# Retrieval scores from two-part operands in three passes instead of fp32 products

### What does this kernel compute?

```python
# x is 8 x 512 x 256; attention, retrieval, attention and a ternary layer are added to x in turn.
# The retrieval (h = 8 heads, nk = 64 keys a side, kd = 128, TOPK = 8):
x = inputs.reshape(b * n, d)
mu = jnp.mean(x, axis=0)
var = jnp.mean(jnp.square(x - mu), axis=0)
xn = (x - mu) * jax.lax.rsqrt(var + BN_EPS) * gamma + beta
q = (xn @ w_q.T).reshape(b, n, 2, h, kd).transpose(2, 0, 1, 3, 4)
sim = jnp.einsum('pbnhd,hkpd->pbnhk', q, keys)
s, i = jax.lax.top_k(sim, k)
...
scores, pk = jax.lax.top_k(all_scores, k)       # over the 64 sums of both sides' best 8
idx = jnp.take_along_axis(all_idx, pk, axis=-1)
o = jnp.einsum('bnd,bnhkd->bnhk', inputs, key_in[idx])
o = jax.nn.gelu(o, approximate=False) * jax.nn.softmax(scores, axis=-1)
return jnp.einsum('bnhk,bnhkd->bnd', o, key_out[idx])
```

### What does the change do?

The weights for the scores are kept as a high and a low part. ScalarE copies the normalised x of a block to a rounded high part; GpSimd subtracts that to get a low part, ahead of its work on the low part of x. The scores take three products of parts in place of each fp32 product, and the first tile's wait for the low part. The weights' low part is made by VectorE at the start.

```diff
--- before.py
+++ after.py
@@ -522,7 +522,8 @@
         key_hi = sb("b_key_hi", [P, C, NV, P], F32R)
         key_lo = sb("b_key_lo", [P, C, NV, P], F32R)
         key_up, gated = cst["key_up"], cst["key_rows"]
-        score_w = sb("b_score_w", [P, C, 2 * H * K])
+        score_hi = sb("b_score_hi", [P, C, 2 * H * K], F32R)
+        score_lo = sb("b_score_lo", [P, C, 2 * H * K], F32R)
         hot_u = cst["hot_u"]
         hot_v = sb("b_hot_v", [P, HALF, NV], F16)
         weigh_v = [cst["weigh_v0"], sb("b_weigh_v1", [P, HALF, 2, 2, NV], F16)]
@@ -532,6 +533,7 @@
         x_hi = sb("b_x_hi", [P, C, R], F32R)
         x_lo = sb("b_x_lo", [P, C, R], F32R)
         x_norm = sb("b_x_norm", [P, C, R])
+        xn_hi, xn_lo = sb("b_xn_hi", [P, C, R], F32R), sb("b_xn_lo", [P, C, R], F32R)
         x_rows = sb("b_x_rows", [P, T, D])
         best = sb("b_best", [P, 2, H, TOP])
         best_at = sb("b_best_at", [P, 2, H, TOP], U32)
@@ -555,6 +557,7 @@
         s_tr, s_act, s_dve = sig("b_s_tr"), sig("b_s_act"), sig("b_s_dve")
         passed = sig("b_passed")
         raw_in, xn_ready = sig("b_raw_in", 16), sig("b_xn", 1, 1)
+        xnh_ready, xnl_ready = sig("b_xnh", 1), sig("b_xnl", 1)
         xh_ready, xl_ready = sig("b_xh", 1), sig("b_xl", 1, 1)
         sims_done, topk_read = sig("b_sims", 2, 2), sig("b_topk_read", 2, 1)
         topk_done, map_done, exp_done = sig("b_topk", 2), sig("b_map", 2), sig("b_exp", 2)
@@ -636,6 +639,11 @@
                         chain.link(last)
                 last.then_inc(map_done.sem, 1)
 
+            def split_norm_low(j):
+                pool.wait_ge(xnh_ready.sem, xnh_ready.at(j, 1))
+                pool.tensor_tensor(xn_lo[:, :, :], x_norm[:, :, :], xn_hi[:, :, :].bitcast(F32), ALU.subtract) \
+                    .then_inc(xnl_ready.sem, 1)
+
             def split_low(j):
                 pool.wait_ge(xh_ready.sem, xh_ready.at(j, 1))
                 pool.tensor_tensor(x_lo[:, :, :], x_raw[:, :, :], x_hi[:, :, :].bitcast(F32), ALU.subtract) \
@@ -645,11 +653,13 @@
                 chain = Chain(pool, pool_own.sem, j * (2 * POOL_TILE) + POOL_TILE)
                 place_picks(j, 1, chain)
                 if more:
+                    split_norm_low(j + 1)
                     split_low(j + 1)
                 if more:
                     place_picks(j + 1, 0, chain)
                 assert chain.n == (2 * POOL_TILE if more else POOL_TILE), chain.n
 
+            split_norm_low(0)
             split_low(0)
             place_picks(0, 0, Chain(pool, pool_own.sem))
             with pool.Fori(0, BLOCKS - 1) as i:
@@ -677,22 +687,23 @@
                     b = (6 + n % 4) % 8
                     if n >= 4:
                         pe.wait_ge(s_act.sem, 6 + n - 3)
-                        pe.wait_ge(s_dve.sem, n - 3)
+                        pe.wait_ge(s_dve.sem, 2 * C + n - 3)
                     for k in range(4):
                         last = pe.transpose(bank[b][:, k * P:(k + 1) * P], setup_rows[:, v + k, c * P:(c + 1) * P], ident[:, :])
                     last.then_inc(s_tr.sem, 1)
                     n += 1
             pe.wait_ge(s_act.sem, 6 + n)
-            pe.wait_ge(s_dve.sem, n)
+            pe.wait_ge(s_dve.sem, 2 * C + n)
 
             def scores(j, t):
                 if t == 0:
-                    pe.wait_ge(xn_ready.sem, xn_ready.at(j, 1))
+                    pe.wait_ge(xnl_ready.sem, xnl_ready.at(j, 1))
                 pe.wait_ge(topk_read.sem, topk_read.at(j, t + 1 - 1))
                 for a in range(2):
                     for c in range(C):
-                        last = pe.matmul(sim_b[a][:, :], x_norm[:, c, t * P:(t + 1) * P],
-                                         score_w[:, c, a * H * K:(a + 1) * H * K], start=(c == 0), stop=(c == C - 1))
+                        rows, cols = slice(t * P, (t + 1) * P), slice(a * H * K, (a + 1) * H * K)
+                        last = three_pass(pe, sim_b[a][:, :], xn_hi[:, c, rows], xn_lo[:, c, rows],
+                                          score_hi[:, c, cols], score_lo[:, c, cols], c == 0, c == C - 1)
                 last.then_inc(sims_done.sem, 1)
 
             def down(j, groups=range(NV // 2)):
@@ -772,7 +783,7 @@
             for a in range(2):
                 for c in range(C):
                     act.wait_ge(s_tr.sem, 2 + 2 * a + c + 1)
-                    act.activation(score_w[:, c, a * H * K:(a + 1) * H * K], bank[2 + 2 * a + c][:, :], ACT.Copy) \
+                    act.activation(score_hi[:, c, a * H * K:(a + 1) * H * K], bank[2 + 2 * a + c][:, :], ACT.Copy) \
                         .then_inc(s_act.sem, 1)
             n = 0
             for c in range(C):
@@ -790,6 +801,8 @@
                     last = act.activation(x_norm[:, c, :], x_raw[:, c, :], ACT.Identity,
                                           bias=bn[:, 1, c:c + 1], scale=bn[:, 0, c:c + 1])
                 last.then_inc(xn_ready.sem, 1)
+                act.wait_ge(xn_ready.sem, xn_ready.at(j, 1))
+                act.activation(xn_hi[:, :, :], x_norm[:, :, :], ACT.Copy).then_inc(xnh_ready.sem, 1)
 
             def split_high(j):
                 act.wait_ge(raw_in.sem, raw_in.at(j, 16))
@@ -825,6 +838,12 @@
 
         @block.vector
         def _(dve):
+            for a in range(2):
+                for c in range(C):
+                    dve.wait_ge(s_act.sem, 2 + 2 * a + c + 1)
+                    cols = slice(a * H * K, (a + 1) * H * K)
+                    dve.tensor_tensor(score_lo[:, c, cols], bank[2 + 2 * a + c][:, :], score_hi[:, c, cols].bitcast(F32), ALU.subtract) \
+                        .then_inc(s_dve.sem, 1)
             n = 0
             for c in range(C):
                 for v in range(0, NV, 4):
```

### Where does the old version spend its time?

The page is one execution under the profiler, slowest core; times in us unless marked ns, Lnnn a source line. Parts: engine busy times, 40 slices in busy tenths (PEclk is TensorE's granted clock), DMA queues, the critical chain, the costliest instruction groups (busy, mean ns, idle before and its releaser), DMA issues. The chain is left out here.

```text
span 2332.7 us, 42050 instructions
## 1 busy us (share of the span) xinstructions
PE 2080.3 (89%) x14854; PEld 1731.0 (74%) x14854; DVE 1752.0 (75%) x5180; ACT 749.6 (32%) x1431; POOL 429.0 (18%) x438
## 2 busy tenths in 40 slices
PE   5658999999999999999999996899899899889987
PEld 4447788888888889888888885666676666767675
DVE  5755887798788888888889885586685858676684
ACT  4434022112211222012211220454554545454452
POOL 4323133212331133113311331100000000000000
PEclk9877999999999999999999998999999999999999
DMA  5450000000000000000000001000000000000000
GB/s 162 165 180 12 8 7 13 13 7 7 13 13 9 8 10 13 13 7 7 13 13 7 7 10 64 18 2 27 0 27 0 27 16 11 27 0 27 0 19 10
DMA packets 51147, 57.97 MB, mean 25 GB/s; under 512 B 4001, under 2 KB 46241, under 8 KB 51105
## 3 DMA queue, kind: packets, MB, share of 16 engines
q1 hardware_dynamic: 48928, 53.23, 7.1%
q10 hardware_dynamic: 2176, 4.19, 0.5%
HBM read 40.64 MB, written 16.78 MB: 25 GB/s over the span
## 5 line engine op out<-in xcount | busy, mean ns | idle before, releaser
L740 PE MATMUL b_bank<-key_up,key_rows 128*128 128x256 f32 x2048 | 452.4, 380 | 0.0
L740 PEld LDWEIGHTS b_bank<-key_up,key_rows 128*128 128x128 f32 x2048 | 388.1, 191 | 58.0 <-issue 7.2
L731 PE MATMUL b_bank<-b_weigh_v,b_hot_u 128*128 128x64 f16 x4096 | 250.5, 252 | 53.3 <-DVE key_rows L944 51.0
L56 PE MATMUL b_bank<-b_x_hi,b_key_lo 128*128 128x256 f32 x1024 | 290.7, 284 | 0.0
L731 PEld LDWEIGHTS b_bank<-b_weigh_v,b_hot_u 128*128 128x128 f16 x4096 | 241.9, 127 | 61.0 <-DVE b_weigh_v L933 58.0
L57 PE MATMUL b_bank<-b_x_lo,b_key_hi 128*128 128x256 f32 x1024 | 285.9, 279 | 0.0
L58 PE MATMUL b_bank<-b_x_hi,b_key_hi 128*128 128x256 f32 x1024 | 285.5, 279 | 0.0
L805 ACT ACTIVATE key_rows<-b_bank 128x512 f32<-128x512 f32 x256 | 153.3, 599 | 289.6 <-PE b_bank L58 289.6
L1450 ACT ACTIVATE c_probs<-c_score,c_nmax 128x576 f32<-128x576 f32 x256 | 189.0, 740 | 175.4 <-DVE c_nmax L1562 171.1
L800 ACT ACTIVATE b_expo<-b_delta 128x64 f32<-128x64 f32 x32 | 8.2, 257 | 670.9 <-DVE b_coords L871 670.8
L1562 DVE TENSOR_REDUCE c_nmax<-c_score 128x1 f32<-128x576 f32 x256 | 188.0, 753 | 24.5 <-PE c_score L58 24.0
(11 more groups left out here) (220 smaller groups left out, 3759.6 us busy)
## 6 DMA issues: line engine op xcount, KB each, us to landing
a_xa<-in_x_dram SPq DMA_DIRECT2D x8, 512.0 KB, 3.5
a_xr<-in_x_dram SPq DMA_DIRECT2D x8, 512.0 KB, 4.8
key_rows<-in_L_ffn_key_in_dram SPq DMA_DIRECT2D x8, 512.0 KB, 4.8
key_up<-in_L_ffn_key_out_dram SPq DMA_DIRECT2D x8, 512.0 KB, 5.8
x_rows<-a_x SPq DMA_DIRECT2D x8, 512.0 KB, 3.5
x_norm_t<-a_xt ACTq DMA_DIRECT2D x8, 512.0 KB, 2.8
b_x_raw<-x_norm_t SPq DMA_DIRECT2D x16, 256.0 KB, 2.7
b_x_rows<-x_rows SPq DMA_DIRECT2D x16, 256.0 KB, 2.6
```

Of the source, the lines that this page charges most:

```text
L56: pe.matmul(out, w_lo, x_hi, start=start, stop=False)
L731: last = pe.matmul(o, hot_u[h][:, m, :], weigh_v[h][:, m, k, :, :], start=(k == 0), stop=(k == 1))
L740: last = pe.matmul(up_b[t][:, 0:D], gated[:, v, t * P:(t + 1) * P], key_up[:, v, :], start=(v == 0), stop=(v == NV - 1))
```

### What were the times without the change?

| | |
|---|---|
| time, median of three runs (lowest to highest) | 2332.93 us (2331.31 to 2334.82) |
| the profiled execution: its own time, its span | 2334.46 us, 2332.7 us |
| mean granted clock of TensorE | 0.971 of full speed |
| TensorE products busy | 2080.3 us, 89% of the span |
| VectorE busy | 1752.0 us, 75% |
| ScalarE busy | 749.6 us, 32% |
| GpSimd busy | 429.0 us, 18% |

### What did the forecast say?

In the retrieval, TensorE's and VectorE's chains were taken to bound the kernel in turns. Per block 1.1 - 0.5 - 0.1 = 0.5 us, plus 7 us over 15 blocks, gave 2339 us, range 2321 to 2346 us.

### Faster or slower?

New time over old: 1.0086, so slower.

| | before | after |
|---|---|---|
| time, median of four runs each (lowest to highest), us | 2332.48 (2331.31 to 2334.82) | 2352.77 (2352.57 to 2353.07) |
| ratio to before | | 1.0086, 95% interval 1.0068 to 1.0103 |
| span of the profiled execution, us | 2332.7 | 2351.3 |
| mean granted clock of TensorE | 0.971 | 0.966 |

The kernel became slower by 20.3 us. The page after: span and busy times of the engines, share of the span, instructions.

The account below looks back on a forecast made before the run.

Parts of the forecast that it names:

- one more GpSimd instruction among VectorE's fp16 multiplications: GpSimd's new subtraction, right behind `place_picks`, excludes VectorE there and lengthens its chain: plus 1.1 us a block.
- the sum: Per block, 1.1 us added less 0.5 and 0.1 us saved: 0.5 us, in 15 blocks plus 7 us.
- The saving: Shorter scores on TensorE: 0.5 us a block for the second tile, 0.1 us for the first, whose rest becomes waiting.
- The start: First scores wait some 2 us longer for the parts; both tiles' scores give about as much back.

### Why was the prediction wrong?

**What was right.** I had forecast that the change makes the kernel slower, by 7 us, since one more GpSimd instruction among VectorE's fp16 multiplications lengthens the chain on which TensorE waits, by more than the shorter scores give back. The runs bear this out. That one instruction is the main cause of the measured outcome, by VectorE's longer chain and by what TensorE's longer wait does to the clock: with GpSimd's subtraction moved behind VectorE's one-hot matrices the changed kernel took 2320.43 us instead of 2352.77 us, and the kernel before with nothing but such a subtraction added took 2357.38 instead of 2332.5 us. Four multiplications of two SBUF tensors took 3.68 us before and 4.79 us with the subtraction among them, while the gate (VectorE's multiplication of the gelus' results by the shares in PSUM) and a subtraction beside it kept their 4.40 and 1.27 us. The page "SBUF — State Buffer" of the Trainium skill ("Who interferes with whom") says that a `tensor_tensor` of VectorE with both inputs in SBUF contends with GpSimd's reads, by an exclusive lock, and that one with at most one input in SBUF does not contend outside the faster two-port modes. The trace agrees on both halves of it, by the four times just given.

**The step that failed: the sum had no term for the clock.** I added 1.1 us of VectorE's chain and took off 0.6 us, and let TensorE's longer wait count as that time alone. But in each block TensorE stands idle in the midst of the first tile's one-hot products, until VectorE has made the matrices and the first gate: 2.36 to 2.50 us in the kernel before, 3.57 us after. In some blocks the granted clock then falls to 1.2 GHz, and the 64 products behind the idle time take 5.36 instead of 3.73 us. That happened in 5 of the 15 blocks behind the first before the change, in 10 after it: 5 x 1.6 = 8 us. Filling the idle time with useless products of about its length took all of these slow groups away and brought the changed kernel to 2339.31 us and the kernel before to 2326.26 us; the loss by the change fell from 20.3 to 13.1 us. Of the 13 us by which the forecast of 7 us fell short, the clock's 8 us are the largest part. The slow groups could be read in the trace before: every third block had one. The block that the prediction was read from had none.

**Terms that were too small.** The chain grew by 1.45 us in the block looked at, not by 1.1: the subtraction takes 1.1 us (3.68 to 4.79), and another 0.4 us is one one-hot matrix that went from 2.28 to 2.69 us. With the subtraction out of the way, that matrix took 2.69 us too, so it is not the subtraction's doing. The timelines suggest the cause, which no run tested alone: as TensorE gets to the first picks sooner, VectorE's idle time ahead of its matrices falls from 3.35 to 2.62 us, and the matrix then lies beside one more of GpSimd's old instructions: the saving upstream moves a collision in.

**The saving was about right.** I had 0.5 us for the second tile and 0.1 us for the first. A block with the subtraction out of the way took 75.07 us, against 75.65 us before, 0.6 us less. That is a net figure, since the 0.4 us of the one-hot matrix are still in it. From the `up` products ahead of the second tile's scores to those behind them TensorE takes 743.98 - 730.75 = 13.23 us there and took 748.28 - 734.40 = 13.88 us before: 0.65 us less, against the 0.5 us forecast. The first tile's scores gave about the 0.1 us forecast (7.29 instead of 7.38 us from the gated products to the first `up` product), and TensorE waits 0.33 us for VectorE's picks behind them.

**The start was taken too lightly.** I had the longer wait for the first parts and the shorter first scores cancel. The first scores start at 203.75 us instead of 201.16 us, since TensorE waits 3.87 us for GpSimd's low part where it had waited 1.86 us. The granted clock behind this wait is 0.50, where the kernel before had 1.00, so that most of the first eight of the twelve products take 0.43 us each where the last ones take 0.23. The first one-hot products of the second block start at 322.97 us instead of 320.77 us: 2.2 us are lost by then.

**The sum, remade.** A block without a slow group takes 632.82 - 556.54 = 76.28 us after and 75.65 us before. There are 14 such distances between the second block's start and the last one's. So 0.63 x 14 = 9 us from the chain, 8 us from five more slow groups, and 2 us from the start make 19 us. The last block starts 1407.50 - 1388.16 = 19.3 us later; the spans differ by 18.6 us and the medians by 20.3 us. My range ended at 2346 us, for want of the clock's term above all, and of the start's.

### What carries over to other kernels?

Before giving an idle engine more work, see what its instructions fall beside: GpSimd was busy 18% of the span, yet each of its instructions that fell among VectorE's multiplications of two SBUF tensors cost VectorE 0.85 to 1.1 us in the blocks read here. Placed beside work that reads PSUM the same instruction was free, and the change a gain, 2320.43 against 2332.5 us. Where TensorE waits on a chain, look at the products behind the wait in all repetitions, not in one: a part of them may already run at the lower clock, and a longer wait adds both to the chain and to their number.

### What did the runs show of the hardware that was not expected?

The length of the idle time does not alone decide on the clock. In the changed kernel the same wait of 3.57 us is followed by a slow group in one block and not in another:

```profile
872.17 5.36 PE L742 MATMUL b_bank<-b_weigh_v,b_hot_u 128*128 128x64 f16 x64 [3.57 <-DVE key_rows L963]
```

```profile
795.90 3.73 PE L742 MATMUL b_bank<-b_weigh_v,b_hot_u 128*128 128x64 f16 x64 [3.56 <-DVE key_rows L963]
```

With waits of 2.62 us the kernel with the moved subtraction had one slow group in 15 blocks, fewer than the kernel before with its shorter waits of 2.36 to 2.50 us, which had 5. In the changed kernel with useless products placed between the two halves of the idle time, a wait of 2.76 us was followed by slow products in every block from the second to the fifteenth, and in the kernel before with its like, a wait of 1.69 us in none. What decides between them is left open; part of the moved kernel's lead over the kernel before, some 4 x 1.6 = 6 of its 12 us, rests on it.
